# The diagonal mask of a causal attention's row maxima: added by VectorE in PSUM instead of by masking products

### Which function is being tuned?

```python
scores = jnp.einsum('bqhd,bkhd->bhqk', q, k) / jnp.sqrt(jnp.float32(D))
causal = jnp.tril(jnp.ones((T, T), dtype=bool))
scores = jnp.where(causal, scores, jnp.float32(-1e+30))
p = jax.nn.softmax(scores, axis=-1)
y = jnp.einsum('bhqk,bkhd->bqhd', p, v).reshape(B, T, C)
```

### What was edited?

The mask is kept once as a 128x128 float32 tile (MD) instead of in two halves for the products (MQ). In a diagonal pair VectorE adds it to the last 128 columns of both banks of the pair in PSUM, in place, waits for that addition to land, and then reduces as before. TensorE no longer issues the four masking products of these pairs, and the scores' second computation keeps its own.

```diff
-        MQ = sb("MQ", [P, 2, P], FP32R)
+        MD = sb("MD", [P, P], FP32)
...
-            sp.dma_start(OT[:, 1, 0:2 * P].rearrange("p (x t) -> p x t", x=2), mask_q).then_inc(consts, 16)
+            sp.dma_start(MD[:, :], mask_q).then_inc(consts, 16)
...
-            act.wait_ge(masks, 3)
+            act.wait_ge(masks, 2)
...
-                dve.reduce_max(mx[:, q % 2, 2 * p:2 * p + 2, i, k], pM[n % 2][:, :, 0:width(c, i, k)], AX.X).then_inc(m_got, 1)
+                w = width(c, i, k)
+                if k == c:
+                    last_keys = pM[n % 2][:, :, w - P:w]
+                    link(dve.tensor_tensor(last_keys, last_keys, MD[:, :].unsqueeze(1).broadcast_to([P, 2, P]), ALU.add))
+                dve.reduce_max(mx[:, q % 2, 2 * p:2 * p + 2, i, k], pM[n % 2][:, :, 0:w], AX.X).then_inc(m_got, 1)
...
-                dve.tensor_copy(MQ[:, :, :].rearrange("p x t -> p (x t)"), OT[:, 1, 0:2 * P]).then_inc(masks, 1)
...
-                                     stk[g % NPAR][r, 1, p, k * QC:k * QC + w], start=True, stop=k != c)
-                if k == c:
-                    pe.wait_ge(masks, 3)
-                    for x in range(2):
-                        r = rows_of(x, P // 2)
-                        pe.matmul(out[:, x, w - P:w], HV[r, 0, :], MQ[r, 0, :], start=False, stop=False)
-                    for x in range(2):
-                        r = rows_of(x, P // 2)
-                        last = pe.matmul(out[:, x, w - P // 2:w], HV[r, 1, :], MQ[r, 1, P // 2:P], start=False, stop=True)
+                                     stk[g % NPAR][r, 1, p, k * QC:k * QC + w], start=True, stop=True)
...
                 diagonal = kt >= TC * c
+                if diagonal:
+                    pe.wait_ge(masks, 2)
```

More of the change, by code:

```diff
@@ L1644 @@
         "ropec": table(cos), "ropes": table(sin),
-        "mqk": row_halves(qk_mask), "mkq": row_halves(qk_mask.T),
+        "mqk": np.ascontiguousarray(qk_mask), "mkq": row_halves(qk_mask.T),
         "identf": np.eye(P, dtype=np.float32), "identb": np.eye(P, dtype=np.float32).astype(bf),
```

### What did one profiled run look like?

One profiled execution on the slowest core, in us unless ns is written; L12 is line 12 of the kernel. 1 busy time (PEld: TensorE's weight loads), 2 busy tenths in 40 slices (PEclk: granted clock), 3 DMA queues, 4 the chain that ended last, 5 costly groups with the idle time before them and its releaser, 6 DMA issues. The chain is left out here.

```text
span 1891.1 us, 38699 instructions
## 1 busy us (share of the span) xinstructions
PE 1679.5 (89%) x15459; PEld 995.7 (53%) x15460; DVE 1147.0 (61%) x1735; ACT 912.9 (48%) x1783; POOL 141.4 (7%) x147
## 2 busy tenths in 40 slices
PE   5887778868999999999999999999780799999997
PEld 3554445534555555555555555554680466666664
DVE  4876779967578878787888878781361111122221
ACT  3553424412477777777777777768660111111111
POOL 1002023320000000000000000000005100000000
PEclk9989879965599999999999999999865899999999
DMA  4001013720133322220101102000606111111110
GB/s 138 3 2 46 3 45 124 210 100 26 42 102 97 103 89 96 76 66 5 58 24 45 37 17 64 5 5 10 192 1 240 60 41 32 35 35 34 34 36 20
DMA packets 84978, 113.33 MB, mean 60 GB/s; under 512 B 29089, under 2 KB 47009, under 8 KB 84290
## 3 DMA queue, kind: packets, MB, share of 16 engines
q1 hardware_dynamic: 79282, 96.96, 16.4%
q0 software_dynamic: 4368, 12.92, 1.8%
q10 hardware_dynamic: 1152, 0.99, 0.2%
HBM read 63.02 MB, written 47.87 MB: 59 GB/s over the span
## 5 line engine op out<-in xcount | busy, mean ns | idle before, releaser
L954 DVE TENSOR_REDUCE mxTB<-PS 128x2 f32<-128x1024 f32 (+3 forms) x640 | 665.7, 1064 | 177.1 <-PE PS L1023 91.8
L931 ACT ACTIVATE PRTB<-PS 128x512 f32<-128x512 f32 (+3 forms) x1280 | 610.2, 532 | 256.8 <-PE PS L1076 130.3
L1093 PE MATMUL PS<-PRTB,V 128*17 128x256 f32 (+4 forms) x4864 | 362.7, 371 | 1.5
L1487 PE MATMUL PS<-WV,xTD 128*128 x560 | 248.3, 596 | 0.9 <-DVE xTD L1439 0.9
L1457 DVE TENSOR_TENSOR uD<-sgD,PS 128x1024 f32<-128x1024 f32 x35 | 42.8, 1222 | 258.0 <-PE PS L1487 258.0
L1023 PE MATMUL PS<-stk 48*128 48x512 f32 (+3 forms) x640 | 168.3, 518 | 28.9 <-DVE mxTB L954 19.9
L1487 PEld LDWEIGHTS PS<-WV,xTD 128*128 128x128 f32 x560 | 104.5, 192 | 119.7 <-issue 119.7
L1023 PE MATMUL PS<-stk1TB 48*128 48x512 f32 (+3 forms) x640 | 148.1, 459 | 10.1 <-DVE mxTB L954 10.1
L1390 ACT ACTIVATE uTD<-PS 128x1024 f32<-128x1024 f32 x35 | 35.8, 1024 | 241.2 <-PE PS L1499 241.2
L1093 PEld LDWEIGHTS PS<-PRTB,V 128*17 128x17 f32 x4864 | 82.0, 96 | 125.7 <-issue 82.0
L1066 PE MATMUL PS<-stk 49*128 49x512 f32 (+3 forms) x640 | 146.6, 418 | 1.7 <-ACT PRTB L931 1.0
(11 more groups left out here) (156 smaller groups left out, 2035.6 us busy)
## 6 DMA issues: line engine op xcount, KB each, us to landing
ptB_dram<-PBPB SPq DMA_DIRECT2D x8, 2048.0 KB, 7.3
stk<-ptB_dram SPq DMA_DIRECT2D x192, 64.0 KB, 2.3
stk1TB<-ptB_dram SPq DMA_DIRECT2D x192, 64.0 KB, 2.3
xs_dram<-ZRTB SPq DMA_DIRECT2D x35, 264.0 KB, 2.2
xsD<-xs_dram SPq DMA_DIRECT2D x35, 264.0 KB, 2.7
WV<-wv_dram SPq DMA_DIRECT2D x32, 256.0 KB, 3.2
X<-x_dram SPq DMA_DIRECT2D x8, 512.0 KB, 9.1
x1d_dram<-X SPq DMA_DIRECT2D x8, 512.0 KB, 2.9
```

The lines of the kernel that those rows point to most:

```text
L931: act.activation(PR[:, n % NP, off:QC], pS[n % 3][:, off:QC], ACT.Exp).then_inc(e_done, 1)
L954: dve.reduce_max(mx[:, q % 2, 2 * p:2 * p + 2, i, k], pM[n % 2][:, :, 0:width(c, i, k)], AX.X).then_inc(m_got, 1)
L1093: last = pe.matmul(pO[HD * j:HD * j + VW, cols], V[:, NT * b + kt, HG * hg + j, :], PR[:, (E * s + j) % NP, cols], start=r in BEGIN, stop= ...
L1487: last = pe.matmul(pG[:, k * QC:(k + 1) * QC], xT[:, j % 2, c, :], WV[:, bass.ds(e * (CH * 2 * F) + c * 2 * F + k * QC, QC)], start=(c == ...
```

### How fast was the old version?

| | before |
|---|---|
| median of 3 runs | 1895.24 us (1878.23 to 1910.97) |
| the profiled execution's own time | 1892.9 us |
| its span | 1891.1 us |
| TensorE (PE) busy | 1679.5 us, 89% |
| VectorE (DVE) busy | 1147.0 us, 61% |
| ScalarE (ACT) busy | 912.9 us, 48% |
| reductions of the pairs (L954) | 665.7 us in 640 |
| idle ahead of them | 177.1 us |

### What happened to the run time?

Run time went up by 6.3%.

The changed kernel took 2005.84 us (median of 4 runs, 1988.85 to 2013.57) against 1888.18 us before (4 runs, 1878.23 to 1910.97): 6.3% slower, ratio 1.063 with a 95% interval of 1.055 to 1.071. The profiled execution took 2013.57 us.

What follows compares the result with a forecast made beforehand. The prediction took TensorE to set the pace before and VectorE after the change. TensorE's saving turns into waits, so only some 8 us for uneven pairs are added to the time before: 1903 us, range 1878 to 1934.

Steps and rivals of the forecast that it cites:

- The saving on TensorE: In 256 diagonal pairs of the causal stage, dropping four products frees up to 0.21 us each, up to 54 us.
- The additions: On VectorE, 256 additions of 128x256 from PSUM at 0.48 us each, waiting included: 123 us in all.
- the idle time: VectorE's idle time in the causal stage: about 18 us in every 100, near 140 us over roughly 770 us.
- the 15 that were added to VectorE's 82: Steady causal stage, per 100 us: VectorE's 82 us of work plus 15 for the additions makes 97 us.
- The limit moves to VectorE and the saving turns into waits: Causal stage: VectorE at 97 us per 100 sets the pace; TensorE's up to 54 us become waits for maxima.
- About 1% of the stage lost to uneven pairs, some 8 us: Causal stage: full-width diagonal pairs take VectorE 1.70 us, two PSUM buffers, backlog not worked off; some 8 us lost.
- The other side: Additions hide in VectorE's idle time, TensorE keeps 40 of up to 54 us: 1855 us; faster by over 2%, chance 0.06.

### Why was the prediction wrong?

The change was forecast to be neutral at 1903 us, 8 us above the 1895.24 us then measured, with a range of 1878 to 1934; it made the kernel 6.3% slower, 1888.18 to 2005.84 us. The main cause is TensorE's clock. Where VectorE, with the additions, falls behind at two places of each group, TensorE pauses up to 1.35 us, and the granted clock drops to half for 3 to 81 us at a time: 405 us of the causal stage ran at 1.2 GHz, half the full clock, against 63 us before. Products of zeros put into those pauses, with all of VectorE's work kept, brought the time to 1897.16 us; the same products at other steps left it at 2036.45 us.

**The saving on TensorE.** It was put at up to 54 us, because from one pair's first product to the next pair's it takes 1.44 us with masking products and 1.23 us without. With the products left out and no addition in their place the kernel took 1862.13 us against 1896.83 us for the kernel before, measured beside it: 35 us, with an interval of 20 to 58 us. The mechanism was right, and the bound held by the median.

**The additions.** They were put at 0.42 us plus 0.06 us of waiting, 123 us in all. They take 0.426 us each, and from the start of an addition to that of its reduction it is 0.45 to 0.47 us. Right. Set against the idle time the sum was a little off: 123 us over some 770 us is 16 us in every 100, not the 15 that were added to VectorE's 82. The Trainium skill ("VectorE: DVE Perf Modes", section "The DRAIN you can't avoid") says that in a chain of VectorE copies a semaphore after each one costs nothing extra. This trace bears that out only to within some 0.1 us: the reduction, which waits for its addition, starts 0.03 to 0.04 us after the addition's end, while an addition that waits for no instruction of VectorE starts up to 0.09 us ahead of the recorded end of the reduction before it.

**The limit moves to VectorE and the saving turns into waits.** Right at full clock: in a stretch of 95 us there VectorE is busy 89.94 us. ScalarE's exponentials are the same work in both kernels, so the share of time in which it is busy measures the pace: 0.739 at full clock, against 0.727 before. By this estimate some 12 us of the 35 would have remained, had the clock stayed up.

**"About 1% of the stage lost to uneven pairs, some 8 us."** This is the step that failed. The prediction saw that a full-width diagonal pair would take VectorE 1.70 us (1.61 us were measured) and that a backlog builds up behind two buffers, but it priced the waits by their length alone. It took the granted clock of 1.00, read in the steady part before, as a constant, and put the loss of clock at nothing. The pauses were already there before the change. Four times in a group TensorE writes a transposition of finished maxima into one of the two buffers, and then waits for VectorE to free the other. These are one group's four waits before (idle time and its cause in brackets). Below them are three of the four in a stretch of the changed kernel at full clock, the last with two shorter ones ahead of it:

```profile
942.15 0.50 PE L1023 MATMUL PS<-stk 48*128 48x512 f32 x2 [0.51 <-DVE mxTB L954]
...
964.86 0.50 PE L1023 MATMUL PS<-stk1TB 48*128 48x512 f32 x2 [0.83 <-DVE mxTB L954]
...
996.11 0.39 PE L1023 MATMUL PS<-stk1TB 48*128 48x256 f32 x2 [0.36 <-DVE mxTB L954]
...
1008.84 0.49 PE L1023 MATMUL PS<-stk1TB 48*128 48x512 f32 x2 [0.83 <-DVE mxTB L954]
```

```profile
1111.32 0.50 PE L1026 MATMUL PS<-stk1TB 48*128 48x512 f32 x2 [1.34 <-DVE mxTB L958]
...
1133.55 0.50 PE L1026 MATMUL PS<-stk 48*128 48x512 f32 x2 [0.82 <-DVE mxTB L958]
...
1161.69 0.45 PE L1026 MATMUL PS<-stk 48*128 48x384 f32 x2 [0.58 <-DVE mxTB L958]
...
1163.03 0.22 PE L1036 MATMUL PS<-IDBTB,nmbTB 128*16 128x128 bf16 x1 [0.42 <-DVE mxTB L958]
1164.36 0.39 PE L1026 MATMUL PS<-stk 48*128 48x256 f32 x2 [1.11 <-DVE mxTB L958]
```

The waits of 0.81 to 0.83 us, 14 of them before at full clock, brought no fall. The two shorter ones, of 0.51 and 0.36 us, stand right behind diagonal pairs and grew with the additions: 0.51 became 1.34 us, and 0.36 became 1.11 us with two more ahead of it, all within 4 us. In the changed kernel 15 such places were reached at full clock, and at 13 of them the clock fell, during the last pause or within 3 us of its end. Against 23 us before, time at half clock now costs 143 us, by the pace at which ScalarE works at either clock; with some 7 us for the moments of change that is 127 us more where 8 were forecast, and the 12 us gained at full clock leave the 115 us by which the stage grew. With the masking products put back, and the addition left out, in just the 10 pairs of 32 that stand ahead of these places, the kernel took 1875.24 us, 1.2% faster than before (interval 0.3 to 2.2%). So the count of additions was not the trouble, but where they bunch: 22 of 32 were still there.

**The other side.** The only alternative given was a faster one, 1855 us. A fall of the clock was not among the rivals at all, although the profile before showed the level of 0.50 in the 60 us from 440 to 500, with TensorE busy 55.53 us of them: the kernel was not safe from it. This is that window (after the times: busy us of TensorE, its weight load, VectorE, ScalarE and GpSimd, then the granted clock):

```profile
440.00:500.00 60.00, 55.53 (x329) 26.62 (x332) 36.07 (x36) 24.67 (x49) 0.00 (x0) 0.50 0.13 40
```

By the Trainium skill ("TensorE: Matmul & The Clock Gate", section "A second HAM failure mode: psum-queue depth-cycling") short idles of TensorE between groups of products can make its clock swing between the two levels; the changed kernel's trace agrees, with 13 falls after pauses of no more than 1.35 us each.

### What carries over to other kernels?

When work moves from TensorE to an engine that then sets the pace, ask not only how long TensorE waits but where the waits bunch; read the granted clock around the tightest places, and give its loss a price of its own. If the sum of a change fits the idle time of the receiving engine only on average, move it only where that engine has slack: here 22 of 32 pairs could take the addition at a gain of 1.2% (interval 0.3 to 2.2%), and all 32 lost 6.3%. A run that fills the pauses with products of zeros tells a clock loss from a throughput loss, if another with the same products elsewhere stands beside it: here 1897.16 against 2036.45 us.

### What did the runs show of the hardware?

- The half clock outlasts the pause ahead of it by far: 3 to 81 us after pauses of at most 1.35 us. After 1360 us in the changed kernel there is hardly work left for VectorE, and TensorE was busy 80.74 of 81 us at 0.50 before it rose again, as the window below shows (columns as in the window above). The Trainium skill ("TensorE: Matmul & The Clock Gate", Part 1) says that the throttled level is the default and that activity releases it. The busy share of the profile alone does not tell when: here it was 99.7% for 81 us, while with the zeros in the pauses the short falls that remained were over after 2 to 9 us. What made the difference was not found out.

```profile
1360.00:1441.00 81.00, 80.74 (x515) 32.95 (x507) 15.95 (x27) 43.59 (x91) 0.00 (x0) 0.50 0.02 4
```

- Products of zeros of 17 columns of weights, in bf16 and adding nothing to the result, were enough to hold the clock at 2.4 GHz where they stood in the pause, but for nine falls of 2 to 9 us.
- The same pause of 1.34 to 1.35 us brought the clock down in one group and left it alone in the next. Waits of 0.81 to 0.83 us stood alone 14 times in the kernel before and were never followed by a fall, yet falls of 2 to 3 us came three times in the kernel with neither the masking products nor the addition, where no pause over 0.12 us stood in the 9 us ahead of them. What sets off a fall is thus known here only in part.
